# Cells of the edge counts worked out in SBUF from the sorted keys, in bit-field addresses and with one scan; zeros from a tile of a seventh

## The edit

`work_out_cells` reads the sorted keys in SBUF in place of three loads; only the keys of neighbouring partitions are fetched, by transposes on TensorE. The flag that a scan gave (`through`) comes from comparing the rank with the place in the row. The address of a cell is put together from bit fields, so a window takes 2^22 cells in DRAM in place of 6272 x 512; the keys still go to DRAM for `describe_edges`, in the block of `work_out_cells`. The counts are transposed into four PSUM banks of their own. The tile of zeros has a seventh of its width, and each fill reads it seven times. Two constant tiles are made by GpSimd ahead of the sort.

```diff
--- before.py
+++ after.py
@@ -35,7 +35,10 @@
 FLOAT_BIT = 0x20000000
 SRC_SHIFT, DST_SHIFT, NODE_MASK = 3, 16, 0x1FFF
 
-COUNT_CELLS = WINDOWS * ROWS * WIN
+WINDOW_BIT, SOURCE_BIT, MARK_BIT = 22, 9, 26
+COUNT_CELLS = WINDOWS << WINDOW_BIT
+FILLS = 7
...
@@ -134,8 +137,7 @@
             return ctx.enter_context(nc.semaphore(name))
 
         raw = sb("raw_edges", [P, 3, COLS], I32)
-        keys_a = sb("keys_a", [P, COLS], F32)
-        keys_b = sb("keys_b", [P, COLS], F32)
+        keys_a, keys_b = mem["keys_a"], mem["keys_b"]
         turned = sb("keys_turned", [P, COLS], F32)
         turned_b = sb("keys_turned_b", [P, COLS], F32)
         zeros = mem["zeros"]
@@ -303,9 +303,11 @@
         @block.scalar
         def _(act):
             act.wait_ge(zeros_set, 1)
-            cells = dram["counts"][:COUNT_CELLS].rearrange("(w p c) one -> w p (c one)", w=WINDOWS, p=P)
+            source = zeros[:].bitcast(F16).unsqueeze(1).broadcast_to([P, FILLS, TILES * WIN // FILLS])
             for w in range(WINDOWS):
-                act.dma_start(cells[w], zeros[:].bitcast(F16)).then_inc(zero_filled, 16)
+                first = w << WINDOW_BIT
+                cells = dram["counts"][first:first + ROWS * WIN].rearrange("(p r c) one -> p r (c one)", p=P, r=FILLS)
+                act.dma_start(cells, source).then_inc(zero_filled, 16)
             act.dma_start(dram["counts"][COUNT_CELLS:].rearrange("(p c) one -> p (c one)", p=P),
                           zeros[:, :SPARE_CELLS // P // 2].bitcast(F16)).then_inc(zero_filled, 16)
             for turn in range(2 * PART_BITS):
@@ -325,16 +327,15 @@
             nc.gpsimd.affine_select(out=ident[:], in_=ident[:], compare_op=ALU.not_equal, fill=1.0, base=0,
                                     pattern=[[-1, P]], channel_multiplier=1).then_inc(ident_done, 1)
             nc.gpsimd.memset(zeros[:], 0.0).then_inc(zeros_set, 1)
+            nc.gpsimd.iota(mem["place_in_row"][:], [[1, COLS]], base=1, channel_multiplier=0,
+                           allow_small_or_imprecise_dtypes=True)
+            nc.gpsimd.iota(mem["spare_cells"][:], [[1, COLS]], base=COUNT_CELLS + WIN + (1 << MARK_BIT), channel_multiplier=COLS)
 
         @block.sync
         def _(sp):
             for n, name in enumerate(("dst", "src", "edge_type")):
                 sp.dma_start(raw[:, n, :], dram[name]).then_inc(edges_in, 16)
             sp.dma_start(mem["packed"][:], dram["packed"]).then_inc(packed_in, 16)
-            sp.wait_ge(ident_zero, 2)
-            sp.wait_ge(keys_step.sem, max(handoffs[-1]))
-            put_keys(sp, dram["keys"], mem["sorted_keys"], mem["guard"], keys_out)
-            sp.wait_ge(keys_out, 48)
             sp.wait_ge(packed_in, 16)
 
 
@@ -359,33 +360,38 @@
         def sem(name):
             return ctx.enter_context(nc.semaphore(name))
 
-        around = sb("keys_before_at_after", [P, 3, COLS], I32)
+        changes = sb("key_changes_along", [P, COLS + 1], I32)
+        same_cell = sb("same_cell_as_before", [P, COLS + 1], F32)
         scratch = [sb(f"scratch_{n}", [P, COLS], I32) for n in range(3)]
-        before_cell = sb("before_in_cell", [P, COLS], F32)
-        ones = sb("ones", [P, COLS], F32)
+        index = sb("cell_index", [P, COLS], I32)
+        one = sb("one", [P, 1], F32)
         rank = sb("rank_in_cell", [P, COLS], F32)
         through = sb("cell_through", [P, COLS], F32)
         count = sb("count_at_last", [P, COLS], F32)
+        ends = sb("row_ends", [P, 2], F32)
+        border = sb("border_rows", [1, 2, P], F32)
         rows = sb("carry_rows", [1, 3, P + 1], F32)
         carry = sb("carry_column", [P, 1], F32)
...
         psum, ident = mem["psum"], mem["ident"]
+        spare, place = mem["spare_cells"], mem["place_in_row"]
         marks = {}
-        index = scratch[2]
+        keys = mem["sorted_keys"]
+        LAST_BANK = 7
 
         block = ctx.enter_context(nc.Block())
 
         @block.vector
         def _(dve):
             v = nc.vector
-            prev, key, nxt = (around[:, n, :] for n in range(3))
-            a, b, c = (s[:] for s in scratch)
+            key = keys.bitcast(I32)
+            a, b, c = (s_[:] for s_ in scratch)
 
             def done(ins):
                 ins.then_inc(*step.add())
@@ -393,39 +399,40 @@
             def settled():
                 dve.wait_ge(step.sem, step.value)
 
-            done(v.memset(ones[:], 1.0))
+            done(v.memset(one[:], 1.0))
             done(v.memset(rows[:], 0.0))
-            dve.wait_ge(keys_in, 48)
-            done(v.tensor_tensor(a, prev, key, ALU.bitwise_xor))
-            done(v.tensor_tensor(b, nxt, key, ALU.bitwise_xor))
-            settled()
-            done(v.tensor_scalar(before_cell[:], a, float(1 << SRC_SHIFT), None, ALU.is_lt))
-            settled()
-            done(v.tensor_tensor_scan(rank[:], before_cell[:], ones[:], 0.0, ALU.mult, ALU.add))
-            done(v.tensor_tensor_scan(through[:], before_cell[:], ones[:], 1.0, ALU.mult, ALU.mult))
+            done(v.memset(border[:], 0.0))
+            done(v.tensor_tensor(changes[:, 1:COLS], key[:, 1:], key[:, :COLS - 1], ALU.bitwise_xor))
+            settled()
+            dve.wait_ge(border_turned, 2)
+            done(v.tensor_copy(border[:, 0, 1:P], psum[0:1, 4, 0:P - 1]))
+            done(v.tensor_copy(border[:, 1, 0:P - 1], psum[0:1, 5, 1:P]))
+            marks["border"] = step.value
+            done(v.tensor_scalar(a, key, DST_SHIFT + 9 - WINDOW_BIT, 31 << WINDOW_BIT,
+                                 ALU.logical_shift_right, ALU.bitwise_and))
+            dve.wait_ge(border_back, 2)
+            done(v.tensor_tensor(changes[:, 0:1], key[:, 0:1], psum[:, 6, 0:1].bitcast(I32), ALU.bitwise_xor))
+            done(v.tensor_tensor(changes[:, COLS:], key[:, COLS - 1:], psum[:, 6, 1:2].bitcast(I32), ALU.bitwise_xor))
+            settled()
+            done(v.tensor_scalar(same_cell[:], changes[:], float(1 << SRC_SHIFT), None, ALU.is_lt))
+            settled()
+            done(v.tensor_tensor_scan(rank[:], same_cell[:, :COLS], one[:].broadcast_to([P, COLS]), 0.0, ALU.mult, ALU.add))
+            settled()
+            done(v.tensor_tensor(through[:], rank[:], place[:], ALU.is_equal))
+            settled()
+            done(v.tensor_scalar(ends[:, 0:1], through[:, COLS - 1:], same_cell[:, 0:1], None, ALU.mult))
             marks["scanned"] = step.value
 
-            done(v.tensor_scalar(nxt, b, float(1 << SRC_SHIFT), None, ALU.is_lt))
-            settled()
-            done(v.tensor_scalar(b, key, SRC_SHIFT, NODE_MASK, ALU.logical_shift_right, ALU.bitwise_and))
-            done(v.tensor_scalar(c, key, DST_SHIFT + 9, 15, ALU.logical_shift_right, ALU.bitwise_and))
-            settled()
-            done(v.scalar_tensor_tensor(out=prev, in0=c, scalar=float(ROWS), in1=b, op0=ALU.mult, op1=ALU.add))
-            done(v.tensor_scalar(a, key, DST_SHIFT, WIN - 1, ALU.logical_shift_right, ALU.bitwise_and))
-            settled()
-            done(v.scalar_tensor_tensor(out=b, in0=prev, scalar=9, in1=a,
-                                        op0=ALU.logical_shift_left, op1=ALU.bitwise_or))
-            settled()
-            dve.wait_ge(spare_done, 1)
-            done(v.copy_predicated(b, nxt, spare[:]))
-            settled()
-            done(v.tensor_scalar(c, b, FLOAT_BIT, None, ALU.bitwise_or))
-            marks["index"] = step.value
+            done(v.tensor_scalar(b, key, SOURCE_BIT - SRC_SHIFT, NODE_MASK << SOURCE_BIT, ALU.logical_shift_left, ALU.bitwise_and))
+            done(v.tensor_scalar(c, key, DST_SHIFT, WIN - 1, ALU.logical_shift_right, ALU.bitwise_and))
+            settled()
+            done(v.tensor_tensor(a, a, b, ALU.bitwise_or))
+            settled()
+            done(v.tensor_tensor(index[:], a, c, ALU.bitwise_or))
 
             dve.wait_ge(rows_turned, 2)
             done(v.tensor_copy(rows[:, 0, 0:P], psum[0:1, 4, 0:P]))
@@ -433,8 +440,10 @@
             settled()
             done(v.tensor_tensor_scan(rows[:, 2, 1:P + 1], rows[:, 1, 0:P], rows[:, 0, 0:P], 0.0, ALU.mult, ALU.add))
             marks["carry_row"] = step.value
+            done(v.copy_predicated(index[:], same_cell[:, 1:].bitcast(I32), spare[:]))
+            marks["index"] = step.value
             dve.wait_ge(carry_turned, 1)
-            done(v.tensor_copy(carry[:], psum[:, 6, 0:1]))
+            done(v.tensor_scalar(carry[:], psum[:, LAST_BANK, 0:1], same_cell[:, 0:1], None, ALU.mult))
             settled()
             done(v.scalar_tensor_tensor(out=count[:], in0=through[:], scalar=carry[:, 0:1], in1=rank[:],
                                         op0=ALU.mult, op1=ALU.add))
@@ -442,46 +451,46 @@
             for bank in range(BANKS):
                 dve.wait_ge(index_turned, bank + 1)
                 lifted = psum[:, bank, :].bitcast(I32).rearrange("q (b p) -> q p b", p=P)[:, :HOLDING, :]
-                v.tensor_scalar(indices_of(mem["cells"])[:, :, 4 * bank:4 * bank + 4], lifted, FLOAT_BIT - 1, None,
```

(45 more changed lines are left out.)

## The computation

```python
def _L0_gnn_ref(x, edge_index, ...):
    ...
    def step(h, w):
        m = h @ w
        agg = jax.ops.segment_sum(m[src], dst, num_segments=n_nodes)
        ...
    h, _ = jax.lax.scan(step, h, conv_w)
    ...
def _L1_gnn_ref(h, weight, bias, src, dst, rel):
    hw = jnp.einsum('ni,rio->rno', h, weight)
    msg = hw[rel, src] + bias[rel]
    agg = jax.ops.segment_max(msg, dst, num_segments=n)
    ...
h = jnp.maximum(_layernorm(x), 0.0)
x = x + _L0_gnn_ref(h, jnp.stack([src, dst]), ...)
h = jnp.maximum(_layernorm(x), 0.0)
x = x + _L1_gnn_ref(h, ..., src, dst, edge_type_8)
```

## The kernel as it stood

| what | before |
|---|---|
| time, median of 3 | 6047.72 us |
| the profiled execution, its time and its span | 6047.1 us, 6045.4 us |
| busy over the span: TensorE, VectorE, ScalarE, GpSimd | 36%, 32%, 6%, 51% |
| issue to landing of the three edge arrays (queued one after the other) | 4.8, 6.9, 8.9 us |
| the three loads of the keys, issue to landing (median) | 7.1 us |
| VectorE on 128x2048: tensor_tensor or scalar_tensor_tensor, tensor_scalar, copy_predicated | 2.29, 1.23, 2.46 us |
| transposes of the 2048 columns of the addresses, and of the counts | 3.68, 3.65 us |
| the fills: landing of one of 6.4 MB (median), issue of all on ScalarE | 99.5 us, from 12.2 to 90.4 us |
| DMA busy with the fills until | about 206 us |
| issue of two loads of a window, 3200 KB each, on SyncE's queue | about 6 us |
| DMA in 12 to 436 us, share and rate | 46%, 200 GB/s |
| pace of the indirect DMAs of the counts | one in 1.26 us |
| last indirect DMA of the counts | before 2560 us |

### One profiled run, no edit

One profiled execution on the slowest core, in us unless ns is written; L12 is line 12 of the kernel. 1 busy time (PEld: TensorE's weight loads), 2 busy tenths in 40 slices (PEclk: granted clock), 3 DMA queues, 4 the chain that ended last, 5 costly groups with the idle time before them and its releaser, 6 DMA issues. The chain is left out here.

```text
span 6045.4 us, 32737 instructions
## 1 busy us (share of the span) xinstructions
PE 2188.1 (36%) x10027; PEld 1132.9 (19%) x10027; DVE 1904.4 (32%) x3520; ACT 364.3 (6%) x571; POOL 3081.6 (51%) x3202
## 2 busy tenths in 40 slices
PE   0112541402233546789999999810000000000000
PEld 0112530201111222344444444400000000000000
DVE  9998972100000010132111111623232222323222
ACT  0100001100000000021111111400000000000000
POOL 0004777777777777600000000067777777777776
PEclk9655555656666778899999999855555555555555
DMA  9301000101112323536777776333323333333332
GB/s 429 158 0 39 0 0 22 43 0 46 50 54 64 96 88 113 151 87 212 234 223 235 225 232 200 141 110 105 102 99 107 100 107 100 105 103 100 107 100 91
DMA packets 501774, 692.56 MB, mean 115 GB/s; under 512 B 107461, under 2 KB 450630, under 8 KB 486454
## 3 DMA queue, kind: packets, MB, share of 16 engines
q1 hardware_dynamic: 397686, 500.79, 24.7%
q0 software_dynamic: 101984, 106.70, 6.7%
q10 hardware_dynamic: 2016, 84.02, 3.2%
HBM read 474.09 MB, written 217.20 MB: 114 GB/s over the span
## 5 line engine op out<-in xcount | busy, mean ns | idle before, releaser
L1533 POOL DMA_INDIRECT gathered<-scratch_table,table_index x1568 | 1490.0, 950 | 1900.6 <-ACTq L1496 1400.3
L118 POOL DMA_INDIRECT scratch_counts<-cells x1568 | 1526.8, 974 | 514.5 <-issue 510.8
L1569 DVE SCALAR_TENSOR_TENSOR best<-best,cap_slots,gathered 128x128 f32<-128x128 f32 x1568 | 554.7, 354 | 1390.0 <-DMA gathered<-scratch_table,table_index 1337.9
L1037 PE MATMUL banks<-counts_window,m_parts 128*128 128x512 f16 (+1 forms) x2548 | 575.6, 389 | 856.9 <-DMA counts_window<-scratch_counts 838.6
L988 PE MATMUL banks<-counts_window,m_parts 128*128 128x512 f16 (+1 forms) x3822 | 791.5, 367 | 14.1 <-ACT sums L1148 12.0
L1597 PE MATMUL banks<-identity,all_through_spread 128*128 128x128 f32 x1 | 0.5, 474 | 2003.8 <-DVE all_through_spread L1580 2003.8
L1258 DVE SCALAR_TENSOR_TENSOR difference<-banks,packed,gate_r 128x512 f32<-128x512 f32 (+1 forms) x65 | 46.8, 719 | 1854.1 <-ACT gate_z L1156 1854.1
L1037 PEld LDWEIGHTS banks<-counts_window,m_parts 128*128 128x128 f16 x2548 | 249.8, 102 | 1177.5 <-issue 904.1
L988 PEld LDWEIGHTS banks<-counts_window,m_parts 128*128 128x128 f16 x3822 | 359.5, 98 | 444.9 <-issue 37.9
L1597 PEld LDWEIGHTS banks<-identity,all_through_spread 128*128 128x128 f32 x1 | 0.2, 181 | 2003.9 <-DVE all_through_spread L1580 2003.9
L724 PE MATMUL banks<-one_hot_low,one_hot_high 128*64 128x128 bf16 x1536 | 183.8, 313 | 135.8 <-DVE one_hot_high L652 135.8
(11 more groups left out here) (233 smaller groups left out, 1969.5 us busy)
## 6 DMA issues: line engine op xcount, KB each, us to landing
counts_window<-scratch_counts SPq DMA_DIRECT2D x48, 3200.0 KB, 11.9
counts_window<-scratch_counts SPq DMA_DIRECT2D x48, 3072.0 KB, 11.4
scratch_maxima<-best SPq DMA_DIRECT2D x98, 1024.0 KB, 4.1
scratch_counts<-zeros ACTq DMA_DIRECT2D x13, 6272.0 KB, 99.5
counts_window<-scratch_counts SPq DMA_DIRECT2D x55, 512.0 KB, 6.0
scratch_counts<-cells POOLq DMA_INDIRECT x1568
scratch_table<-table_rows SPq DMA_DIRECT2D x49, 512.0 KB, 2.6
gathered<-scratch_table,table_index POOLq DMA_INDIRECT x1568, 2.5
```

The costliest lines, as they stand in the source:

```text
L118: nc.gpsimd.indirect_dma_start(out=dram["counts"], out_offset=bass.IndirectOffsetOnAxis(ap=indices[:, s, j:j + 1], axis=0), in_=counts[:, ...
L1037: last = mm(bank, source[:, k, i, :], counts[:, at_, :width], start=(is_first and n == 0 and i == 0), stop=(is_last and n == len(places) - ...
L1533: nc.gpsimd.indirect_dma_start(out=rows[:, slot, j, :], out_offset=None, in_=dram["table"], in_offset=bass.IndirectOffsetOnAxis(ap=mem["ta ...
L1569: v.scalar_tensor_tensor(out=best[:, slot, j, :], in0=before, scalar=cap_slots[:, slot, j:j + 1], in1=rows[:, slot, j, :], op0=ALU.min, op ...
```

## Measured

Run time stayed within half a per cent, down by 0.18%.

The changed kernel takes 6036.04 us, the median of 18 runs (6027.88 to 6043.06); the kernel before took 6046.30 us, the median of 18 runs beside them. The ratio is 0.9982, 95% interval 0.9976 to 0.9989, so about 10 us less (7 to 14 by the interval). One run of the kernel before was slow, 6441.76 us; the ratio leaves it out and goes by the means of the others, 6046.3 and 6035.2 us, 11.1 us apart. The range of the prediction holds it, by 1 us; its middle, 6028 us, was 8 us too low. "Faster by over 0.2%", which had been given 0.87, did not come, as the gain is 0.18% (0.11 to 0.24%). The profiled execution of the changed kernel is the longest of the 18, 6043.06 us with a span of 6041.2 us, so places in its trace are compared, and not its span.

The account below looks back on a forecast made before the run. Bound: a chain without overlap of sort, cells, then 1568 indirect DMAs on GpSimd. Winning 22.5 us before the first, less 3 us for later edges, nets about 19.5 us: 6028 us, range 6019 to 6037.

Parts of the forecast that it names:

- Faster by over 0.2%: Whole kernel: the case that its time falls by more than 0.2%, chance 0.87.
- the gain before the first indirect DMA reaches the end one for one: Indirect DMAs on GpSimd: they keep their own pace, so time won before the first, at 516.78 us, shortens the kernel equally.
- The trip of the keys through DRAM: Between the sort's last exchange and the cells' first pass: keys kept in SBUF win 13.3 us, some 2 us remaining.
- VectorE's passes and the transposes: Working out cells: scan replaced 2.1 us, operations dropped 4.7, counts' own banks 3.7 won; border keys cost 1.3.
- the tail: Last address pass to first indirect DMA: counts' transposes in their own banks follow the addresses' without waiting, 3.7 us won.
- The later landing of the edges: Kernel start: fills begin 9 us earlier, so edge arrays land near 15.5 us rather than 10.6, 3 us lost.
- ScalarE's queue would be free in time: ScalarE before its first copy, at 179.65 us: issuing fills of seven times the descriptors was expected not to delay it.
- the hold: ScalarE held issuing fills until zeros land near 206 us: first copy 26 us late, about 6051 us, called unlikely.
- the wide windows cost nothing: Count matrix in DRAM: wider windows change addresses, not the number of descriptors or bytes, so no time was charged.

## Looking back

### Why the prediction was right in its direction and 8 us off in its size

**The main cause.** The kernel got about 10 us faster (6046.3 to 6036.0 us) because working out the cells in SBUF wins 25.5 us between the sort and the first indirect DMA, of which the fills from a tile read seven times take 14.4 us back before it: 12.5 us by holding ScalarE's queue until 192.83 us (its first copy of transposed keys was due near 181.6 us and, after a table load of 1.3 us, came at 194.12), and 1.9 us by delaying the edges. The sum, 11.1 us, fits the measured gain, 10.3 us by the medians and 11.1 by the means. Each part was measured alone: with the whole tile of zeros put back the changed kernel took 6018.6 us (27.5 less than before), and the kernel before with the seven-piece fills alone took 6062.6 us (16.5 more).

**Luck in the number.** The time lies 1 us inside the predicted range, and only because two terms were off the other way: the cells won 3 us more than the 22.5 forecast, and the edges cost 1.9 us and not 3. With those two as forecast, a hold of 12.5 us would have led to some 6041 us, outside it. That the kernel would be faster by over 0.2% had been given 0.87; it was 0.18%.

**That the gain before the first indirect DMA reaches the end one for one: right.** The 1568 indirect DMAs run at their own pace. With the whole tile put back they start 26.3 us earlier and the kernel is 27.5 us shorter. From the last one's start to the end of the span there were 3488.5 us in the kernel before and 3487.1 us in that run.

**The trip of the keys through DRAM, 13.3 us won: right, a little low.** VectorE began its passes on the cells 15.35 us after the last exchange of the sort; it begins 1.04 us after it, so 14.3 us. The prediction had left 2 us for the meeting at the block's end and the small memsets.

**VectorE's passes and the transposes, 22.5 us won with the above: right, 3 us low.** From VectorE's first full-width pass on the keys to the first indirect DMA it was 41.8 us and is 30.6 us: 11.2 us, of which 9.2 were forecast. The comparison that replaces the second scan takes 2.29 us where the scan took 4.40, as forecast. What was low is the tail: from the end of the address tile's last pass to the first indirect DMA it was 14.2 us and is 8.2: 6.0 won, where 3.7 had been forecast. The counts' transposes follow the addresses' at once, in banks of their own, and no longer wait 4.6 us. They also take 2.67 us and not 3.65, at a granted TensorE clock of 0.72 of full speed, the mean over a stretch that lies at 1.2 GHz in part and at 2.4 in part, and not 0.50, which is 1.2 GHz; the engine had just transposed the addresses without a gap. These rows are the last pass and the counts' transposes, first in the kernel before, then in the changed one:

```profile
501.36 1.23 DVE L427 TENSOR_SCALAR scratch<-scratch 128x2048 int32<-128x2048 int32 x1
...
511.10 3.65 PE L457 MATMUL banks<-identity,count_at_last 128*128 128x128 f32 x16 [4.62 <-DVE cells L445]
```

```profile
495.05 2.39 DVE L443 COPY_PREDICATED cell_index<-same_cell_as_before,spare_cells 128x2048 int32<-128x2048 int32 x1
...
500.97 2.67 PE L473 MATMUL banks<-identity,count_at_last 128*128 128x128 f32 x16
```

**The later landing of the edges, 3 us lost: right in mechanism, measured 1.9.** The memset fell from 10.55 to 1.59 us, the fills began at 3.3 in place of 12.2 us, and the last edge array took 12.5 us to land in place of 8.9. VectorE read at 14.25 us rather than at the 15.5 forecast. The Trainium skill ("DMA: Bandwidth & Descriptors", section "Queues, rings and completion order") says that each DMA engine takes turns between the queues that have work for it. The traces agree: with the fills issued behind the edges on SyncE's one queue the landing was again 8.9 us.

**The step that failed: that ScalarE's queue would be free in time.** The prediction named the hold as the way to a slower kernel, with ScalarE's first copy 26 us late, and set it aside because loads of 3200 descriptors are issued in 3 us each; its sum held zero for it. It was 12.5 us: not all or nothing, but a queue that comes free some 20 us before the zeros are in. The 3 us are a mean of two unlike issues: of each pair of loads the first took 0.4 us and the second 5.2 to 6.4 us. And with at most one load ahead of it, neither says how long a queue is held that 14 fills keep full. The evidence was in the trace of the kernel before: there the last fill, a small one of 512 KB, already took 12.94 us to issue on a queue that was full, and 1264 packets had not landed when it was done:

```profile
77.43 12.94 ACTq L309 DMA_DIRECT2D scratch_counts<-zeros  x1
```

With six times the packets in the same 84 MB, about the same count of packets, 1336, is 8.8 MB, the last 20 us or so of the fills. The fills end near 214 us, so the queue comes free at about 193 us. Two more sizes fit: with a quarter tile read four times ScalarE was free at 176.9 us and the kernel took 6024.4 us, with a fourteenth read fourteen times at 208.6 us and 6052.7 us.

The Trainium skill ("DMA: Bandwidth & Descriptors", section "Issuing engines are not separate DMA queues") says that issuing on several engines saves only the time a sequencer takes to start a DMA, usually small next to the DMA itself. The transfers here bear out the first half: they ended near 214 us from either queue. The second half does not hold for this case: the issues of 14 DMAs held ScalarE for 190 us, of some 210 us that the transfers took, and with the issues moved to SyncE and nothing else changed the kernel went from 6036.0 to 6023.2 us, some 3.5 us of that by the edges that now went first.

**That the wide windows cost nothing: right within what was measured.** With windows of 8192 in place of 6272 rows put into the kernel before and nothing else, it took 6044.1 us, a ratio of 0.9998 (0.9988 to 1.0007), so 4 us at most.

### What to carry to other kernels

A DMA whose source repeats a small tile moves the same bytes in more pieces, and the engine that issues a series of them is held while too many pieces of the earlier ones are waiting. So put long series of such DMAs on an engine that has no other work until they have landed, or choose pieces large enough that the engine is free when it is needed: here four pieces a row cost nothing of this kind, seven cost 12.5 us and fourteen some 29. To see it beforehand, look at how long the last issues of a series took in the trace at hand, and count the packets that had not landed when the last was through. Work at the head of the held engine is late by more than the hold, if it starts with a load of a table: that was 1.3 of the 12.5 us.

### What the runs showed of the hardware

- In a long series of fills, a queue of hardware-issued DMAs held its engine until some 1230 to 1340 packets were left to land, at pieces of 50, 12.5 and 7 KB (50.3, 14.4 and 8.8 MB), on ScalarE's and on SyncE's queue alike; at 3.5 KB it was 1534. Without the packets of the last DMA itself (144, and 272 at 3.5 KB) these are 1084 to 1262. When the second of two loads in pieces of 1 KB had been issued, 4503 to 4916 packets were left, of which some 3088 were its own. The count was taken in one execution each, and what sets it stays open.
- The zeros were written at 431 to 432 GB/s in pieces of 50 KB, at 417 to 420 in pieces of 7 KB and at 404 in pieces of 3.5 KB (from 100 to 206 us). In pieces of 7 KB they ended some 7 us later than in pieces of 50 KB, near 214 in place of 207 us, though begun 9 us earlier: the DMA engines had been busy with edges and weights in the kernel before (86% of the first 12 us, against 82%), so the early start won little, and the lower rate cost more.
- A memset of GpSimd of 10.55 us and an operation of VectorE on 8 columns stand in the trace of the kernel before with the same start and duration (1.64 and 1.66 us, 10.55 us); with the memset of 1.59 us that operation took 1.60 us. The Trainium skill ("SBUF — State Buffer", section "SBUF: two separate sides") says that the pair of ports which the two engines share is taken by an exclusive lock for a whole instruction; these rows are in line with it.
